# Two gated attention layers on one core: other orders of loads, normalisations, weight parts and last down projections at the three ways between passes, and other SBUF places for two stacks and the probabilities

### Which function is being tuned?

```python
x = L0_attn_x
xn = _layernorm(x, axis=-1)
s = _L0_attn_ref(xn, ...)                 # ternary weights
g = _silu(_L0_ffn_ref(xn, ...))           # sigmoid(x@w1) * (x@w2), ternary, 704 wide
x = x + s * g
xn = _layernorm(x, axis=-1)
s = _L1_attn_ref(xn, ...)                 # dense weights, biases
g = _silu(_L1_ffn_ref(xn, ...))           # silu gate * up, 1024 wide, 2 of every 4 kept, then down
x = x + s * g
return x
...
scores = jnp.where(causal, scores, jnp.finfo(scores.dtype).min)
attn = jax.nn.softmax(scores, axis=-1)
out = jnp.einsum('bhqk,bhkd->bhqd', attn, v)
```

### What does the change do?

- First way (`gate_0` to `heads_0`): the load of `small` (the biases) is issued at block 1 instead of behind the whole gate pass's stores; the issue of the maxima's load is placed ahead of the last stores; the sigmoid and gate of block 6 are done behind the values of block 7; of the last 8 early max tiles 3 stand ahead of the last down projection and 5 behind it, where all 8 stood between its halves.
- Second way (`heads_0` to `gate_1`): the load of x for block 1 is issued at group 3 of the last batch and not behind the last stores; the first half of its normalisation (its statistics) moves into the attention pass at slots 18 and 20 of group 3; the low parts of the two up weights move from slots 4 and 8 of group 2 to slots 16 and 20.
- Third way (`gate_1` to `heads_1`): `stack_2` and `stack_3` change SBUF places with `probs`; `stack_2` is loaded with `stack_1` at the end of the gate pass, `stack_3` piece by piece beside group 0, where both were loaded at the start of the attention pass; early max tiles are 5, 3, 20, 3, 3 over the points where they were 6, 3, 15, 0, 10, and the turn of the maxima stands ahead of both halves of the last down projection, behind 28 tiles and not 24. The first exponential additionally waits for the last down projection and the stores of the parts.

```diff
--- before.py
+++ after.py
@@ -68,8 +68,8 @@
           "hT0": 108544, "hT1": 124928, "raw_wo": 124928, "raw_down": 133120, "g_out": 141312, "x_in": 145472, "xn": 149568,
           "xT_0_0": 153664, "xT_1_0": 157760, "xT_0_1": 161856, "xT_1_1": 165952, "up0": 170048, "raw_q": 186432,
           "beats": 188928}
-HEADS_1 = {"probs": 0, "v_0": 32768, "turned": 41472, "inverse": 43520, "pair": 43584, "attn0": 49152, "attn1": 57344,
-           "stack_2": 65536, "stack_3": 81920, "v_1": 98304, "attn_raw": 108544, "x_old": 110592, "g_in": 114688,
+HEADS_1 = {"stack_3": 0, "stack_2": 16384, "v_0": 32768, "turned": 41472, "inverse": 43520, "pair": 43584, "attn0": 49152, "attn1": 57344,
+           "probs": 65536, "v_1": 98304, "attn_raw": 108544, "x_old": 110592, "g_in": 114688,
            "s_scaled": 118784, "stack_0": 145472, "stack_1": 161856}


@@ -297,7 +297,7 @@


     HIGH_AT = {(1, 18): 0, (1, 22): 1, (3, 8): 2, (3, 12): 3}
-    LOW_AT = {(2, 4): 0, (2, 8): 1, (3, 10): 2, (3, 14): 3}
+    LOW_AT = {(2, 16): 0, (2, 20): 1, (3, 10): 2, (3, 14): 3}

     def __init__(self):
         self.weights = None
@@ -432,8 +432,8 @@

     def early_sync(sp, point, heads):

-        if point in (0, 4):
-            load_x(sp, point // 4, heads.out_stored)
+        if point in (0, 3):
+            load_x(sp, point // 3, heads.out_stored)
         begin.load_early(sp, point, heads)

     def sync(sp, heads_before, beside):
@@ -468,11 +468,14 @@
                 load_x(sp, k + 2, x_stored)
             beside(sp, k)
             store_parts(k, 0)
+            if not sparse and k == BLOCKS - 1:
+                beside(sp, BLOCKS)
             if k:
                 store_g(k - 1)
             store_v(k)
             store_parts(k, 1)
-        beside(sp, BLOCKS)
+        if sparse:
+            beside(sp, BLOCKS)
         store_g(BLOCKS - 1)

     def inverse_deviation(pool, k):
@@ -610,6 +613,8 @@
                 elif chunk[0] == "v":
                     if not sparse:
                         take_v(k)
+                        if k == BLOCKS - 1:
+                            out_sigmoid(k - 1)
                 else:
                     _, half, m = chunk
                     chunk_gate(k, half, m)
@@ -633,7 +638,7 @@
                 if sparse and k == 0 and n == 0:
                     late(act)
                 beside(act, k, n)
-            if k:
+            if k and (sparse or k < BLOCKS - 1):
                 out_sigmoid(k - 1)
         for m in range(NCH):
             high_part(BLOCKS - 1, 1, m)
@@ -654,6 +659,9 @@
         for section in range(4):
             if (g, n) == (2, 16 + section):
                 layer_norm(nc, dve, 0, section, ln_sems, ln_bufs)
+        for section in range(2):
+            if (g, n) == (3, 18 + 2 * section):
+                layer_norm(nc, dve, 1, section, ln_sems, ln_bufs)

     def start_vector(dve):
         low_xT(dve, 0)
@@ -740,12 +748,14 @@
                 elif chunk[0] == "v":
                     if sparse:
                         take_v(k)
+                    elif k == BLOCKS - 1:
+                        out_gate(k - 1)
                 else:
                     _, half, m = chunk
                     split = first_half_ahead(k, half)
                     if sparse and split:
                         two_of_four(*split, m)
-                    if half == 0 and k < BLOCKS - 1:
+                    if half == 0 and k < BLOCKS - 1 and not (sparse and k == 0 and m < 2):
                         layer_norm(nc, dve, k + 1, m, ln_sems, ln_bufs)
                     if half and m == NCH - 1 and k < BLOCKS - 1:
                         low_xT(dve, k + 1)
@@ -764,7 +774,7 @@
                 if sparse and k == 0 and chunk == ("h", 1, 1):
                     begin.vector_late(dve)
                 beside(dve, k, n)
-            if k and not sparse:
+            if k and not sparse and k < BLOCKS - 1:
                 out_gate(k - 1)
         if sparse:
             for section in range(4):
@@ -774,12 +784,12 @@
                         low_part(nc.vector, dve, BLOCKS - 1, 0, m)
             for m in range(NCH):
                 low_part(nc.vector, dve, BLOCKS - 1, 1, m)
-            for place_ in range(4):
-                beside(dve, BLOCKS, place_)
+            for at in range(5):
+                beside(dve, BLOCKS, at)
         else:
             beside(dve, BLOCKS, 0)
+            beside(dve, BLOCKS, 1)
             out_gate(BLOCKS - 1)
-            beside(dve, BLOCKS, 1)

     def turn(pe, k):
         for ki in range(KI):
@@ -894,13 +904,14 @@
             beside(pe, BLOCKS, 0)
             down(BLOCKS - 1, 0)
             beside(pe, BLOCKS, 1)
+            beside(pe, BLOCKS, 2)
             down(BLOCKS - 1, 1, range(2))
-            beside(pe, BLOCKS, 2)
+            beside(pe, BLOCKS, 3)
             down(BLOCKS - 1, 1, range(2, BT))
-            beside(pe, BLOCKS, 3)
+            beside(pe, BLOCKS, 4)
         else:
+            beside(pe, BLOCKS, 0)
             down(BLOCKS - 1, 0)
-            beside(pe, BLOCKS, 0)
             down(BLOCKS - 1, 1)
             beside(pe, BLOCKS, 1)

@@ -928,6 +939,11 @@
         block_taken(engine, BLOCKS - 1)
         engine.wait_ge(low_done, hidden_no(BLOCKS, 0, 0))
         engine.wait_ge(qk_low, qk_no(BLOCKS, 0, 0))
+        if sparse:
+
+            engine.wait_ge(down_done, BLOCKS * 2)
+            for s in parts_stored:
+                engine.wait_ge(s, 16 * BLOCKS)

     def stored(engine):

@@ -963,8 +979,8 @@

-EARLY = ([(k, n) for k in range(3, 7) for n in range(5)] + [(7, 0), (7, 1), (7, 2), (7, 3), (7, 7), (7, 8)] + [(8, 0)] * 8,
-         [(7, n) for n in range(5, 11)] + [(8, 0)] * 3 + [(8, 1)] * 15 + [(8, 3)] * 10)
+EARLY = ([(k, n) for k in range(3, 7) for n in range(5)] + [(7, 0), (7, 1), (7, 2), (7, 3), (7, 7), (7, 8)] + [(8, 0)] * 3 + [(8, 1)] * 5,
+         [(7, n) for n in range(5, 10)] + [(8, 0)] * 3 + [(8, 1)] * 20 + [(8, 3)] * 3 + [(8, 4)] * 3)
 FIRST_TURN = ((7, 6), (8, 2))


@@ -1045,8 +1061,11 @@
             give(("M", no), [4, 5])
         else:
             take(("M", no), piece_of(no % SLOTS)[3], LATE_BANK)
-        if no == SLOTS - 1:
-            give((("m", 0), 0), [4])
+        if no + 1 == sum(at < FIRST_TURN[layer] for at in EARLY[layer]):
+            if layer == 0:
+                give((("m", 0), 0), [4])
+            else:
+                take((("m", 0), 0), BANK // 2, LATE_BANK)
     for no in range(B * GROUPS * SLOTS):
         b, g, n = no // (GROUPS * SLOTS), no // SLOTS % GROUPS, no % SLOTS
         if small_at(b, g, n):
@@ -1210,6 +1229,7 @@
         elif k == 8:
             gate.block_taken(sp, 7)
             load_stack(sp, 0, 1)
+            load_stack(sp, 0, 2)
             load_v(sp, 0)
             load_max(sp, 0, 0)

@@ -1226,12 +1246,11 @@

         gate.stored(sp)
         if layer == 1:
-            load_stack(sp, 0, 2)
-            load_stack(sp, 0, 3)
+            gate.computed(sp)
         for b in range(B):
             for g in range(GROUPS):
                 to_b, to_g = (b + 1, g - 1) if g else (b, GROUPS - 1)
-                loads = to_b < B and (b or g)
+                loads = to_b < B and (b or g or layer == 1)
                 for n in range(SLOTS):

                     after(sp, exp_done, slot_no(b, g, n))
@@ -1700,8 +1719,12 @@
         @block.sync
         def _(sp):
             sp.dma_start(consts[:], consts_dram).then_inc(consts_loaded, 16)
-            gate_0.sync(sp, None, heads_0.early_sync)
-            sp.dma_start(small[:], small_dram).then_inc(small_loaded, 16)
+            def beside_0(engine, k):
+                if k == 1:
+                    engine.dma_start(small[:], small_dram).then_inc(small_loaded, 16)
+                heads_0.early_sync(engine, k)
+
+            gate_0.sync(sp, None, beside_0)
             heads_0.sync(sp, lambda engine, point: gate_1.early_sync(engine, point, heads_0))
             gate_1.sync(sp, heads_0, heads_1.early_sync)
             heads_1.sync(sp, no_work)
```

### What did one profiled run look like?

One profiled execution on the slowest core, in us unless ns is written; L12 is line 12 of the kernel. 1 busy time (PEld: TensorE's weight loads), 2 busy tenths in 40 slices (PEclk: granted clock), 3 DMA queues, 4 the chain that ended last, 5 costly groups with the idle time before them and its releaser, 6 DMA issues.

```text
span 1580.4 us, 52102 instructions
## 1 busy us (share of the span) xinstructions
PE 1467.3 (93%) x22428; PEld 945.8 (60%) x22428; DVE 1258.1 (80%) x1927; ACT 938.3 (59%) x1358; POOL 482.2 (31%) x647
## 2 busy tenths in 40 slices
PE   5999998999999999887999999988799999999996
PEld 4877784445454454346888888875345545545543
DVE  7766746998988888827988888887698898898871
ACT  5555554776776776774444444431477676676684
POOL 2554551335334344341000000000133533434434
PEclk9999999999999999999999999997899999999998
DMA  3377721524515425023122212235652451452401
GB/s 135 130 164 189 182 96 42 124 61 108 129 45 137 100 65 177 4 67 116 34 81 81 76 54 81 81 74 108 82 132 52 111 127 45 132 105 62 107 4 54
DMA packets 119973, 148.21 MB, mean 94 GB/s; under 512 B 10720, under 2 KB 92768, under 8 KB 119392
## 3 DMA queue, kind: packets, MB, share of 16 engines
q1 hardware_dynamic: 119744, 144.88, 35.5%
HBM read 93.19 MB, written 50.86 MB: 91 GB/s over the span
## 4 chain that ended last, share of the span: by engine, by line
PE 76%; DVE 14%; issue 4%; ACT 2%; DMA 2%; POOL 1%; SPq 1%; POOLq 0%; DVEq 0%; ACTq 0%
PE ps L1514 15%; PE ps L1557 15%; PE ps L1579 14%; PE ps L822 11%; PE ps L858 9%; DVE max_in L1403 6%; PE ps L833 4%; PE ps L1489 3%; PE ps L844 2%; PE ps L1519 1%; ACT a_probs L1375 1%; DVE f_hT L488 1%; PE ps L1479 1%; DVE f_beats L703 1%; DVE f_hid L667 1%
## 5 line engine op out<-in xcount | busy, mean ns | idle before, releaser
L1403 DVE TENSOR_REDUCE max_in<-ps 128x2 f32<-128x1024 f32 (+3 forms) x768 | 700.7, 948 | 118.9 <-PE ps L1514 76.6
L1375 ACT ACTIVATE a_probs<-ps 128x1024 f32<-128x1024 f32 (+3 forms) x768 | 598.3, 810 | 270.8 <-PE ps L1557 267.8
L1514 PE MATMUL ps<-a_stack 96*32 96x512 bf16 (+5 forms) x5736 | 410.5, 329 | 35.6 <-DVE max_in L1403 26.8
L1557 PE MATMUL ps<-a_stack 99*32 99x512 bf16 (+3 forms) x6144 | 388.7, 328 | 9.1 <-issue 2.8
L1579 PE MATMUL ps<-a_probs,a_v 128*17 128x512 f32 (+3 forms) x3072 | 322.2, 491 | 8.9 <-issue 4.1
L1514 PEld LDWEIGHTS ps<-a_stack 96*32 96x32 bf16 (+1 forms) x5736 | 163.8, 96 | 243.9 <-DVE max_in L1403 92.7
L822 PE MATMUL ps<-f_xT,f_up 128*128 128x512 f32 x1152 | 289.8, 402 | 17.8 <-DVE f_hid L667 9.6
L1307 POOL TENSOR_SCALAR_AFFINE_SELECT a_probs<-a_probs 128x512 f32<-128x512 f32 x256 | 167.1, 653 | 374.6 <-ACT a_probs L1375 372.2
L822 PEld LDWEIGHTS ps<-f_xT,f_up 128*128 128x128 f32 x1152 | 216.2, 192 | 73.3 <-DVE f_hid L667 16.3
L1557 PEld LDWEIGHTS ps<-a_stack 99*32 99x32 bf16 x6144 | 123.4, 96 | 123.8 <-DVE max_in L1403 34.5
L1519 PE MATMUL ps<-causal,ident_b 128*32 128x32 bf16 (+2 forms) x3820 | 187.3, 186 | 3.8 <-issue 3.8
(11 more groups left out here) (111 smaller groups left out, 1320.3 us busy)
## 6 DMA issues: line engine op xcount, KB each, us to landing
a_stack<-qk_parts SPq DMA_DIRECT2D x384, 128.0 KB
qk_parts<-f_parts SPq DMA_DIRECT2D x32, 768.0 KB, 5.9
values<-f_v_out SPq DMA_DIRECT2D x16, 544.0 KB, 4.3
a_v<-values SPq DMA_DIRECT2D x64, 136.0 KB, 2.7
gate<-f_g_out SPq DMA_DIRECT2D x16, 512.0 KB, 3.0
a_g_in<-gate SPq DMA_DIRECT2D x32, 256.0 KB, 4.1
f_x_in<-in_x SPq DMA_DIRECT2D x8, 512.0 KB, 4.4
a_x_old<-in_x SPq DMA_DIRECT2D x16, 256.0 KB, 2.8
```

Source lines behind the costliest of these rows:

```text
L1375: nc.scalar.activation(probs[:, at:at + 2, 0:w], pair_at(("E", no), w), ACT.Exp).then_inc(exp_done, 1)
L1403: nc.vector.tensor_reduce(max_in[:, gn % 2, piece, 2 * p:2 * p + 2, i], pair_at(("M", no), w), AX.X, ALU.max).then_inc(max_taken, 1)
L1514: ins = nc.tensor.matmul(out[c:c + strip], q_stack[g][0:PRODUCTS, head, i * P + c:i * P + c + strip], keys, start=True, stop=True)
L1557: ins = nc.tensor.matmul(out[c:c + VW], k_stack[g][0:PRODUCTS + MAXROWS, head, j * P + c:j * P + c + VW], q_stack[g][0:PRODUCTS + MAXROWS, ...
```

### How long did it take before?

| | |
|---|---|
| median of 3 runs | 1581.41 us (1579.78 to 1584.92) |
| the profiled execution's own time | 1582.12 us |
| its span in the profile | 1580.4 us |
| PE busy | 1467.3 us (93%) |
| DVE busy | 1258.1 us (80%) |
| ACT busy | 938.3 us (59%) |
| POOL busy | 482.2 us (31%) |
| chain that ended last | PE 76%, DVE 14%, issue 4%, ACT 2%, DMA 2% |

### What was expected?

TensorE was taken to set the pace inside the passes, its work unchanged, so gains lay only in its waits in the three ways. 6 + 7 + 7 = 20 us gave 1561.5 us, range 1552 to 1573.

### Faster or slower?

Change in run time: -1.6%.

The kernel became faster: 1555.82 us (1552.77 to 1562.1, 4 runs) against 1583.16 us for the kernel before beside it (1579.78 to 1585.38), a ratio of 0.9842 with a 95% interval of 0.9804 to 0.988. The profiled execution took 1558.64 us, with a span of 1556.9 us, 23.5 us less than before. PE's busy time fell by 6.8 us with the same number of matmuls, so most of what left is idle time of PE. From the page after: PE's busy time, and its tenths over the span.

A forecast was written before the change was run, and what follows sets the result against it.

The forecast's parts named there:

- First way: Between first gate pass and first attention pass: biases' load (4.59 us) leaves the chain; with block 6's earlier gate, 6 us.
- Second way: First attention pass to second gate pass: low weight parts moved behind the maxima, x loaded earlier; 7 us.
- Third way: Second gate pass to last attention pass: earlier third-stack load removes most of two holes, first scores come earlier; 7 us.
- The first half: Second way: x's load, 4.66 us on the chain, issued a group earlier with statistics done ahead; about 4 us.
- The second half: Second way: two low weight parts, 2.28 us each on VectorE, moved behind its last maximum; about 3 us.
- The way to a slower kernel that was named: Third stack's transfer and 20 maxima delay first scores some 20 us, second way gives nothing: near 1588 us; slower, chance 0.03.

### Why was the prediction right in total, and where it was wrong?

It said 1561.5 us with a range of 1552 to 1573 us and a sum of 20 us from three ways; the kernel took 1555.82 us, 27.3 us less than before by medians and 23.5 us less by the profiles. That the total held was luck in part: the third way (from the second gate pass to the last attention pass) gave more than twice its term, for a reason that the prediction did not have, and the second way half of its own.

**The main cause.** Most of the gain, 15.4 of 23.5 us by the two traces, comes from the end of the second gate pass and the start of the last attention pass; "the way" below is that stretch, from the first half of the down projection of block 6 to the second transposition of the weighted values, 118.3 us before and 102.9 us after. Before, the loads of two stacks were issued there in one go, and TensorE stood still for 3.80 and 4.09 us without waiting for anything that the program names; it had run out of its own instructions, whose fetch stood behind that traffic. The granted clock then fell from 1.00 to 0.50, an estimated 4.7 us more from busy time and clock. From the first exponential to the end of the way it took 41.8 us before and 29.2 us after, 12.7 us less, and these holes and the clock account for 12.6 us of it. The first exponential came 2.8 us later as well, measured from the start of the way (76.5 us against 73.7 us). Together that is the 15.4 us. The change issues one of the two stacks earlier and spreads the other over the first group. With the loads and the order of tiles, turn and last down projections all put back, the way grew by 13.6 us and the kernel took 1565.74 us, a ratio of 0.991 to the kernel before where the changed kernel has 0.9842.

**First way: the biases' load leaves the chain, 6 us in all.** The size fits, but no run tested it. The load of 4.59 us is gone from the chain, and from the down projection of block 6 (second half) to the first transposition of the attention pass the time fell from 43.5 to 36.3 us, 7.3 us. In all seven traces of kernels with this change that stretch took 35.7 to 36.6 us. None of this was undone in a run, so how it is shared between the biases, the earlier gate of block 6 and the order of the last tiles stays open. In the gate pass ahead of it 1.7 us were lost; the first transposition lies anywhere from 255.9 to 262.3 us in the seven kernels that share this change, so a microsecond or two there means nothing.

**Second way: 7 us, of which 4 for the load of x and 3 for the moved weight parts.** The first half is right in its mechanism and in size: the stretch behind the attention pass fell by 3.9 us, and with that load and its normalisation put back it grew by 5.6 us, while VectorE waited 6.1 us for the load. The second half was too large: with the two low parts put back between the maxima, the stretch from the 28th to the 32nd transposition at the end of the attention pass grew by 0.8 us over the changed kernel, and by 1.8 us over the 50.2 us of four other kernels with the same second way. The kernel took 1553.36 us then, not to be told from the changed one. Between the 27th and the 29th transposition 4.8 us are lost, but 4.0 us of it come back by the end of the pass. Most of the miss, 3.0 of 3.5 us, is a hole of 3.39 us beside the load of the up weights, where before one of 1.57 us stood. That it comes from the change is not shown, and there is a reason against it: over eight traces that stretch took between 9.3 and 13.4 us with the same instructions in it, and a kernel that equals the changed one up to there (the loads of the third way put back) took 9.3 us and had no hole.

**Third way: 7 us, the two holes read as TensorE waiting for stacks.** This step failed, in its cause and in its size. The reading was open to doubt from the chain itself: a wait for a load would stand at the first matmul of a tile that reads that stack, and these holes lie between matmuls of one tile or group. What showed it was traffic without use: with 1.5 MB more loaded into a place that nobody reads, and the third stack early as in the changed kernel, a hole of 3.48 us came back and the way grew by 6.2 us. With the two stacks' loads at the pass's start again the wait for the stack itself cost TensorE 0.26 us, the holes inside the group 2.9 us. The size came out too small because the sum took the holes only in part and the clock behind them not at all.

**What ran short was TensorE's code.** At each of the holes of 3.4 us and more in this way the queues show 8 to 11 us of nothing but data at over 100% of their share, then one packet of 16 KB on the instruction queue, and TensorE's next matmul 2 to 4 us behind it; in the changed kernel such packets come 4 to 10 us apart. That the packets are TensorE's, and that the holes are the ends of what a packet brought, shows in a count. The trace before has 45489 instructions of TensorE (matmuls, weight loads, and what its sequencer does) and 177 packets, 257 for each packet; after it is 45514 and 178, or 256. Counted from the start of the trace, the holes of 3.80 and 4.09 us stand behind instruction 26306 and 26561, 255 apart, the one of 6.64 us behind 26561 again, and the one of 3.48 us behind 26817. In all eight traces there are 21 holes of over 0.6 us named "issue" without a semaphore in front, the one of 3.39 us in the second way among them; every one stands 193 or 194 instructions past a multiple of 256. (The hole of 2.11 us with the two loads put back has semaphores in front of it and stands at 195.) A wait for data has no reason to keep to such a grid. The packets keep to it too: the next one starts 0.7 to 0.8 us (median of either trace) after TensorE has passed such a point, so TensorE has one stretch of 256 instructions in hand, some 5 us of work in this pass, while it comes. Ahead of the holes of 3.80, 4.09, 3.48 and 6.64 us it started 6.9, 9.0, 5.8 and 8.7 us after that point, ahead of the one of 3.39 us 7.3 us after it. The Trainium skill, "Runtime: NRT & Kernel Launch", section "Instruction fetch mechanics", says that each engine's code streams through a small memory in blocks of 16 KiB which the sequencer fetches by a DMA queue of its own, and that the cost is mostly hidden. The trace agrees on the blocks (177 packets, 2.90 MB before). It disagrees on "hidden" where bulk loads fill the queues: 7.9 us of holes before, 6.64 us in one piece with the third way put back.

**The size of a hole is explained in part.** It is how late the packet comes, less the work that TensorE has in hand. Why a packet came 5.8 us late in one kernel and 9.0 us late in another stays open. With the loads alone put back the holes took 2.9 us, with loads and tiles 7.3 us behind the first scores, before 7.9 us. How much traffic stands in the queues when TensorE passes a point of the grid would do it, and differs between these kernels, but no run varied that alone. The tiles' order alone gave 3.8 us, some of it clock: with ten tiles behind the last down projection the granted clock was 0.50 in the 4 us after, with three it was 1.00.

**The way to a slower kernel that was named**, the third stack's transfer ahead of the values and the first maxima in one queue, did not happen: the queues were at rest from 1090 to 1096 us, before the first scores, and the first exponential came 73.7 us behind the start of the way against 73.4 us with that transfer put back behind it.

### What carries over to other kernels?

Idle time marked "issue" in the middle of a tile or group was not a wait for data here: look at the instruction queue and the DMA share of the 10 us ahead, and count the engine's instructions up to it, before giving it to the nearest load. Where one engine runs hundreds of short instructions, it paid here to spread bulk loads over time or to issue them where that engine runs fewer. Count the clock behind a hole as well as the hole. An engine that is late can get it back where it has slack, so a moved operation is priced by the mark behind the slack, not by the one next to it.

### What did the runs show of the hardware that was not expected?

- With 1.3 to 1.6 MB moving at 141 to 144 GB/s, the next 16 KB packet of instructions came so late that TensorE stood still for 3.5 to 6.6 us, and in the longest of these holes all five engines for 4 us.
- TensorE's code comes in packets of 16 KB for 256 instructions, one stretch ahead, and the holes from its fetch keep to that grid: 21 of 21 stand 193 or 194 instructions past a multiple of 256.
- Behind the hole of 3.80 us the granted clock was 0.50 for 6 us although TensorE was busy again at once; behind one of 6.64 us it was 0.50 from 1116 to 1120 us. That level, 0.50, is the lower of two, 1.2 GHz. The Trainium skill, "TensorE: Matmul & The Clock Gate", section "Part 1: The HAM clock gate", describes the clock as gated to half by inactivity; these rows agree.
- Runs of one and the same kernel spread by up to 1.3% (before: 1565.81 to 1586.69 us in one comparison). Over eight traces, holes of 0 to 3.39 us stood in one stretch of equal instructions; that such holes are the reason for the spread was not shown.
